# A decoder layer on eight cores: latent product in column halves, keys and values in row halves, the bias by one-row matmuls, keys ahead of queries

## The chip, the cores and the metric

The kernel runs on the 8 cores of one Trainium2 chip. Each core computes one decoder layer for one sequence of 512 tokens with 256 features, without talking to the others. The metric is the device time in microseconds (us) of the slowest core, as the median of several executions. Engines are named as in the profile: PE is TensorE (PEld its weight loads), DVE is VectorE, ACT is ScalarE, POOL is GpSimd, SP is the engine that only issues DMAs here.

## What is computed

The layer has three parts, each followed by a residual add and a layer norm: a linear attention with latent keys and values, a softmax attention over a context of 512 tokens, and a feed-forward part with four experts that share weights up to a low-rank term. The change is in the first part, which the reference states as follows (16 heads of 16 features, latent of R = 64):

```python
q = (x @ Wq + bq).reshape(b, t, H, DH)
kv = ((x @ Wd + bd) @ Wu + bu).reshape(b, t, H, 2 * DH)
k, v = (kv[..., :DH], kv[..., DH:])
q = elu(q) + 1.0
k = elu(k) + 1.0
context = einsum('bthd,bthe->bhde', k, v)
out = einsum('bthd,bhde->bthe', q, context)
k_sum = k.sum(axis=1)
z = 1.0 / (einsum('bthd,bhd->bth', q, k_sum) + 1e-06)
out = out * z[..., None]
return out.reshape(b, t, D) @ Wo + bo
```

All of it is computed in fp32; elu(y) + 1 is made as min(exp(y), 1) + relu(y).

## The kernel before

Each engine has its own program with waits on semaphores written out by hand; the order of instructions in a program is the order in which that engine runs them. P is 128; T = 512 tokens are NT = 4 tiles of 128; D = 256 features are C = 2 chunks of 128. `ps` is the whole of PSUM, 8 banks of 512 fp32 columns; every use of a bank is fixed by hand. A `project` is a product of 512 columns over the two chunks of the features.

The opening runs as follows. SP loads the transposed input `xT` in two halves, then `w_u` (65 rows: the 64 rows of Wu and a row with the bias bu), then waits for the second half of `w_dq` and issues all the other input loads (L368 to L381). ScalarE issues the loads of `w_dq` (Wd and Wq side by side) and of `cols`, which holds the columns of biases (L587 to L589).

TensorE (L1062 to L1098): nine matmuls on a zero tile (`keep_warm`, L1059) into bank 7; the latent product for chunk c=0 (L1044: 64 output rows, all 512 tokens, into bank 0); six more on the zero tile; the latent product for chunk c=1; query chunk 0 (`project`, L1038) into bank 5; then, with the waits for `w_u`, for the latent in SBUF and for VectorE's constants, keys and values (L1075): for each of the four token tiles one product of the 65 rows of `lat` (64 and a row of ones, which brings the bias) with the 512 columns of `w_u`, into banks 1 to 4, keys in the left half of a bank and values in the right; then query chunk 1 into bank 6. When all keys and values are in SBUF (`k_ready`, `v_copied`) it computes the context product (L1084), one bank for each feature chunk (`CTX_BANK`), and when that has been masked by heads, the product of the queries with it (L1094).

ScalarE (L608 to L614): copies the latent product to `lat` with its bias (L610); takes query chunk 0 (`q_parts`: relu, L600, and exp, L601, 512 columns each); the keys of the four token tiles (`k_parts`: relu, L605, and exp, L606, 256 columns each); query chunk 1.

VectorE (L735 to L783): memsets of the zero tile, of the row of ones in `lat` and of columns of ones in `kv`; the sum of query chunk 0 (`q_sum`, L764); for each token tile the copy of the values (`v_copy`, L755) and the sum of the keys (`k_sum`, L759); then the head mask on the context (`ctx_mask`, L776 and L777) for chunk 0, the sum of query chunk 1, the mask for chunk 1.

GpSimd prepares constants until about 15 us and then adds a bias row to `x` (L462) as soon as `x` has landed.

Of the kernel before, what the change touches and what calls it, by code (L numbers as in the profile page):

```python
# [13 lines left out]
P = 128  # L14
ALU = mybir.AluOpType
ACT = mybir.ActivationFunctionType
# [53 lines left out]
def decoder_layer(nc, d):  # L70
    T, D = d["x"].shape
    E, R = d["ffn_A"].shape[:2]
    F = d["ffn_WiT"].shape[1]
    RL = d["attn_Wu"].shape[0] - 1
    NT, C, FC = T // P, D // P, F // P
    ER = E * R
    GC = 32
# [21 lines left out]
    with ExitStack() as ctx:  # L99
# [3 lines left out]
        def sem(name):  # L103
            return ctx.enter_context(nc.semaphore(name))
# [48 lines left out]
        with ExitStack() as early:  # L153
            def sb_early(name, shape, dt=F32):
                return early.enter_context(nc.sbuf_tensor(name, shape, dt))

            w_dq = sb_early("w_dq", [P, C, RL + D])
            w_d, w_q = w_dq[:, :, 0:RL], w_dq[:, :, RL:RL + D]
            w_u = sb_early("w_u", [RL + 1, 2 * D])
            w_o = sb_early("w_o", [P, C, D])  # L160
            w_q2 = sb_early("w_q2", [P, C, D])
            w_k2 = sb_early("w_k2", [P, C, D])
            w_v2 = sb_early("w_v2", [P, C, D])
            x = sb_early("x", [P, NT, D])
            xT = sb_early("xT", [P, C, T])
            x1T = xT
            ctxT = sb_early("ctxT", [P, C, T])
            qT = sb_early("qT", [P, C, T])
            qexp = sb_early("qexp", [P, C, T])
            qf = qexp  # L170
            lat = sb_early("lat", [RL + 1, T])
            q2 = qT
            kexp = sb_early("kexp", [P, NT, D])
            
            kv = sb_early("kv", [P, NT, KV])
            ctxbd = sb_early("ctxbd", [P, C, P + HL])
            zden = sb_early("zden", [P, NT, C, HL])
            pick = [sb_early(f"pick{i}", [P, GH, ROWS], BF16) for i in range(NSPLIT)]
            kf = sb_early("kf", [P, C, T])
            q_part = [sb_early(f"q_part{i}", [P, C, T], BF16) for i in range(NSPLIT)]  # L180
            k_part = [sb_early(f"k_part{i}", [P, C, T], BF16) for i in range(NSPLIT)]
# [34 lines left out]
        w_dq_in = [sem(f"w_dq_in{c}") for c in range(C)]  # L216
        cols_in = sem("cols_in")
        rows_in = sem("rows_in")
        w_u_in = sem("w_u_in")
        x_in = sem("x_in")  # L220
        ctxT_in = sem("ctxT_in")
# [70 lines left out]
        LAST_BANK = (SC[0], SC[1] + 1)  # L292
        HALVES = 2 * NG
        HT = GH // 2 * NT
        CTX_BANK = (7, 5)
        K_BANK = (0, 4)
        V_BANK = (2, OB)
        HALF_BANK = (6, 7, 5)
        PICK_BANK = (OB, 3, 0, 1)
# [60 lines left out]
        @block.sync  # L360
        def _(sp):
            def load(dst, src, signal):
                sp.dma_start(dst, src).then_inc(signal, 16)

            def by_chunk(name):
                return d[name].rearrange("(c p) n -> p c n", p=P)

            for c in range(C):  # L368
                load(xT[:, c, :], xT_v[:, c, :], xT_in[c])
            load(w_u[:, :], d["attn_Wu"], w_u_in)  # L370
            sp.wait_ge(w_dq_in[C - 1], 16)
            load(ctxT[:, :, :], c_v, ctxT_in)
            load(w_k2[:, :, :], by_chunk("xattn_WkT"), w_k2_in)
            load(rows[:, :], d["rows"].partition_broadcast(P), rows_in)
            load(x[:, :, :], x_v, x_in)
            load(w_v2[:, :, :], by_chunk("xattn_WvT"), w_v2_in)
            load(w_o[:, :, :], by_chunk("attn_Wo"), w_o_in)
            load(w_q2[:, :, :], by_chunk("xattn_WqT"), w_q2_in)
            load(loraB[:, :], d["ffn_BT"], loraB_in)
            load(w_o2[:, :, :], by_chunk("xattn_WoT"), w_o2_in)  # L380
            load(w_ga[:, :, :], by_chunk("ffn_WgA"), w_ga_in)  # L381


            def stack_K(c, part, a):
                for t in range(NTERM):
                    if K_PART[t] == part:
                        sp.dma_start(KS[t * DH:(t + 1) * DH, a * HL + c:(a + 1) * HL:C, :],
                                     k_part[part][a * P // 2:(a + 1) * P // 2, c, :]).then_inc(KS_in[C * c + a], 16)

            def stack_Q(c, part, signal, count):  # L390
                sp.wait_ge(signal, count)
                for t in range(NTERM):
                    for a in range(1 - c, 2):
                        if Q_PART[t] == part:
                            sp.dma_start(QS[t * DH:(t + 1) * DH, a * HL + c:(a + 1) * HL:C, :],
                                         q_part[part][a * P // 2:(a + 1) * P // 2, c, :]).then_inc(QS_in[c], 16)

            for c in range(C):
                sp.wait_ge(khi_ready, c + 1)
                stack_K(c, 0, 0)  # L400
                sp.wait_ge(kmid_ready, c + 1)
                stack_K(c, 1, 0)
                sp.wait_ge(klo_ready, c + 1)
                stack_K(c, 2, 0)
                if c == 0:
                    for part in range(NSPLIT):
                        stack_K(c, part, 1)
            stack_Q(0, 0, qhi_ready, 2)
            stack_Q(0, 1, qmid_ready, 2)
            stack_Q(0, 2, qlo_ready, 2)  # L410
            for part in range(NSPLIT):
                stack_K(1, part, 1)
            stack_Q(1, 0, qhi_ready, 3)
            stack_Q(1, 1, qmid_pool, 1)
            stack_Q(1, 2, qlo_pool, 1)

            sp.wait_ge(QS_in[1], 16 * 2 * NTERM)
            sp.wait_ge(mx_free, NT * (GH - 1) + 1)
            sp.wait_ge(V_done, KT)
            load(w_i[:, :].rearrange("p (c n) -> p c n", c=C), by_chunk("ffn_WiT"), w_i_in)  # L420
            load(w_out[:, :].rearrange("p (c n) -> p c n", c=FC), by_chunk("ffn_WoT"), w_out_in)

            sp.wait_ge(setup_pool, SETUP_LORA)
            for t, w in enumerate(K_PART):
                sp.dma_start(lora_k[t * DH:(t + 1) * DH, :], loraB_part[w][:, :]).then_inc(lora_in, 16)

            for h in range(2):
                sp.wait_ge((fin_act, fin_dve)[h], NT // 2)
                sp.dma_start(out_v[:, 2 * h:2 * h + 2, :], fin[:, 2 * h:2 * h + 2, :]).then_inc(out_st, 16)
            sp.wait_ge(out_st, 16 * 2)  # L430
# [152 lines left out]
        def _(act):  # L583
# [16 lines left out]
                nc.scalar.activation(qT[:, c, :], ps[:, bank, :], ACT.Relu, bias=b_q[:, c:c + 1])  # L600
                nc.scalar.activation(qexp[:, c, :], ps[:, bank, :], ACT.Exp, bias=b_q[:, c:c + 1]).then_inc(q_exp, 1)  # L601

            def k_parts(j, bank):
                act.wait_ge(kv_done, j + 1)
                nc.scalar.activation(kv[:, j, 0:D], ps[:, bank, 0:D], ACT.Relu)  # L605
                nc.scalar.activation(kexp[:, j, :], ps[:, bank, 0:D], ACT.Exp).then_inc(k_exp, 1)  # L606

            act.wait_ge(cols_in, 16)  # L608
            act.wait_ge(lat_done, 1)
            nc.scalar.activation(lat[0:RL, :], ps[0:RL, 0, :], ACT.Identity, bias=b_d[0:RL, :]).then_inc(lat_ready, 1)  # L610
            q_parts(0, 5)
            for j in range(NT):
                k_parts(j, 1 + j)
            q_parts(1, 6)  # L614

            def K_high(c):
# [116 lines left out]
        @block.vector  # L733
        def _(dve):
            nc.vector.memset(warm[:, :], 0.0).then_inc(warm_ready, 1)  # L735
            nc.vector.memset(lat[RL:RL + 1, :], 1.0)
            nc.vector.memset(kv[:, :, D:KV].rearrange("p j (c a) -> p j c a", c=C)[:, :, :, P:P + 1], 1.0)\
                .then_inc(setup_dve, 1)

# [10 lines left out]
                nc.vector.tensor_scalar(nmean[k][:, js], mv[k][:, js, 0], -1.0, None, ALU.mult)\  # L750
                    .then_inc(nmean_ready[k], 1)

            def v_copy(j, bank):
                dve.wait_ge(k_exp, j + 1)
                nc.vector.tensor_copy(kv[:, j, D:KV].rearrange("p (c a) -> p c a", c=C)[:, :, 0:P],  # L755
                                      ps[:, bank, D:2 * D].rearrange("p (c a) -> p c a", c=C)).then_inc(v_copied, 1)

# [4 lines left out]
            def q_sum(c):  # L762
                dve.wait_ge(q_exp, c + 1)
                nc.vector.scalar_tensor_tensor(qT[:, c, :], qexp[:, c, :], 1.0, qT[:, c, :], ALU.min, ALU.add)\  # L764
                    .then_inc(qT_ready, 1)


            q_sum(0)
            for j in range(NT):
                v_copy(j, 1 + j)  # L770
                k_sum(j)

            def ctx_mask(c):
                dve.wait_ge(ctx_done, c + 1)
# [259 lines left out]
        def _(pe):  # L1034
# [28 lines left out]
            keep_warm(7, 9)  # L1063
            for c in range(C):
                if c:
                    keep_warm(7, 6)
                pe.wait_ge(w_dq_in[c], 16)
                pe.wait_ge(xT_in[c], 16)
                project_half(0, w_d, xT, slice(0, RL), c, lat_done, RL)
            project(5, w_q, xT, chunk(0), q_done)  # L1070
            pe.wait_ge(w_u_in, 16)
            pe.wait_ge(lat_ready, 1)
            pe.wait_ge(setup_dve, 1)
            for j in range(NT):
                nc.tensor.matmul(ps[:, 1 + j, :], lat[:, chunk(j)], w_u[:, :], start=True, stop=True).then_inc(kv_done, 1)  # L1075
            project(6, w_q, xT, chunk(1), q_done)


# [430 lines left out]
```

## Time and profile before

| | |
|---|---|
| median of 3 runs | 144.08 us (143.97 to 144.33) |
| the profiled execution | 143.97 us |
| its span, slowest core (spans of all cores) | 141.8 us (140.5 to 141.8 us) |
| PE busy | 128.2 us, 90% of the span |
| DVE busy | 99.2 us, 70% |
| ACT busy | 73.0 us, 51% |
| POOL busy | 64.3 us, 45% |
| share of PE in the chain of work that ended last | 70% |

The span runs from the first to the last instruction of a core; the rest of the execution's time lies around it. A busy share is an average over the whole span, while a stage is set by what ends last in it; so the stage of the change is read from the chain and the timeline. Matmuls are pipelined: a line of the timeline gives the start of a group and its length up to the modelled end of its last matmul, and the next matmul can start before that. An fp32 matmul stands in the trace as two records, so that the eight records of L1075 are four matmuls.

### The profile page before, as it was taken

The page shows a single profiled execution, that of the slowest core. Times are in us where ns is not written, and L with a number is a line of the kernel's source. Part 1 is how long each engine was busy: PE and PEld are TensorE (multiplying, and loading weights), DVE is VectorE, ACT ScalarE, POOL GpSimd, SP SyncE. Part 2 cuts the span into 40 slices and gives each one's busy share as a digit, 9 for nine tenths or more (in the row PEclk, how much of TensorE's full clock was granted, in tenths as well). Part 3 has the DMA queues.
Part 4 walks back from the last instruction along what each step waited for, and adds up shares of the span by engine and source line. Part 5 has one row for each costly group of instructions (what it writes and reads, how often), then busy time and mean ns, then how long its engine had stood idle before and what let it go on. Part 6 is the DMA issues. An engine that isn't in the chain of part 4 may idle for free.

```text
span 141.8 us, 2171 instructions; the slowest of 8 cores (140.5 to 141.8 us)
## 1 busy us (share of the span) xinstructions
PE 128.2 (90%) x748; PEld 68.9 (49%) x748; DVE 99.2 (70%) x229; ACT 73.0 (51%) x110; POOL 64.3 (45%) x103
## 2 busy tenths in 40 slices
PE   6999999988899999999999999999979989999900
PEld 2234676755436433322332223326549954799900
DVE  2004576976898998989898974582843939999782
ACT  3017604163267789797779776844073026663030
POOL 6899491544709624256570600000245001999230
PEclk9999999999999999999999999999999999999996
DMA  4549940232232321992000000000000000000003
GB/s 123 156 145 227 299 136 0 74 106 82 96 111 99 107 103 27 295 306 34 0 5 0 0 0 0 5 0 0 0 0 5 2 0 0 0 5 0 0 0 148
DMA packets 8968, 9.55 MB, mean 67 GB/s; under 512 B 2237, under 2 KB 7613, under 8 KB 8958
## 3 DMA queue, kind: packets, MB, share of 16 engines
q1 hardware_dynamic: 8526, 9.09, 21.4%
q10 hardware_dynamic: 432, 0.33, 1.0%
q8 instruction: 6, 0.10, 0.3%
q14 instruction: 4, 0.03, 0.1%
HBM read 5.94 MB, written 0.52 MB: 46 GB/s over the span
## 4 chain that ended last, share of the span: by engine, by line
PE 70%; DVE 18%; ACT 5%; issue 3%; POOL 2%; POOLq 1%; DVEq 0%
PE ps L1232 10%; PE ps L1191 8%; PE ps L1363 8%; PE ps L1220 8%; DVE nm L830 7%; PE ps L1385 7%; PE ps L1059 5%; PE ps L1038 3%; PE ps L1044 2%; PE ps L1075 2%; DVE stats L742 2%; PE ps L1126 2%; PE ps L1256 2%; PE ps L1132 2%; PE ps L1375 2%
## 5 line engine op out<-in xcount | busy, mean ns | idle before, releaser
L830 DVE TENSOR_REDUCE nm<-ps 128x1 f32<-128x512 f32 x64 | 40.7, 685 | 5.1 <-PE ps L1191 5.1
L679 ACT ACTIVATE prob<-ps 128x1024 f32<-128x1024 f32 x32 | 32.1, 1022 | 8.8 <-PE ps L1220 8.3
L1191 PE MATMUL ps<-KS,QS 96*128 96x512 bf16 x64 | 21.9, 381 | 1.9 <-ACT QS L596 1.0
L1220 PE MATMUL ps<-QS,KS 99*128 99x512 bf16 x64 | 18.8, 380 | 0.0
L574 POOL TENSOR_TENSOR hid_part<-prob,hid_part 128x512 fp32r<-128x512 f32 x7 | 11.9, 1737 | 11.5 <-ACT hid_part L596 11.5
L1232 PE MATMUL ps<-prob,V 128*32 128x512 f32 x128 | 16.8, 604 | 0.0
L1191 PEld LDWEIGHTS ps<-KS,QS 96*128 96x128 bf16 x64 | 6.1, 96 | 18.3 <-DVE nm L830 12.0
L468 POOL TENSOR_TENSOR rstd<-vareps,half 128x2 f32<-128x2 f32 x4 | 2.8, 695 | 26.0 <-DVE vareps L748 25.9
L1385 PE MATMUL ps<-w_out_part,hid_part 128*128 128x256 f32 x96 | 12.5, 289 | 0.0
L1363 PE MATMUL ps<-x2T_part,w_i_part 128*128 128x256 f32 (+1 forms) x72 | 12.5, 327 | 0.0
L1385 PEld LDWEIGHTS ps<-w_out_part,hid_part 128*128 128x128 f32 x96 | 12.0, 189 | 0.3
L596 ACT ACTIVATE QS<-ps 3x512 bf16<-3x512 bf16 (+1 forms) x18 | 10.6, 587 | 2.7 <-PE ps L1155 1.8
L1059 PE MATMUL ps<-warm 128*128 128x512 bf16 x32 | 10.1, 450 | 1.2 <-DVE warm L735 1.2
L1363 PEld LDWEIGHTS ps<-x2T_part,w_i_part 128*128 128x128 f32 x72 | 10.2, 190 | 1.2 <-issue 0.2
L764 DVE SCALAR_TENSOR_TENSOR qT<-qexp,qT 128x512 f32<-128x512 f32 x2 | 1.4, 685 | 10.6 <-ACT qexp L601 10.6
L1220 PEld LDWEIGHTS ps<-QS,KS 99*128 99x128 bf16 x64 | 5.6, 98 | 6.2 <-issue 2.6
L1010 DVE TENSOR_TENSOR prob<-prob,O 128x512 f32<-128x512 f32 x8 | 7.8, 972 | 0.3
L526 POOL CAST nm_part<-nm 128x8 bf16<-128x8 f32 x6 | 1.1, 191 | 14.3 <-DVE nm L830 14.3
L596 ACT ACTIVATE hid_part<-prob 128x512 fp32r<-128x512 f32 x7 | 4.4, 633 | 4.9 <-PE ps L1385 3.1
L458 POOL MEMSET KS<- 3x8192 bf16 x1 | 6.9, 6919 | 0.1
L596 ACT ACTIVATE attT<-ps 128x512 f32<-128x512 f32 (+1 forms) x6 | 2.9, 490 | 7.3 <-PE ps L1104 5.5
L1059 PEld LDWEIGHTS ps<-warm 128*128 128x128 bf16 x32 | 3.4, 111 | 6.4 <-issue 3.2
(192 smaller groups left out, 212.0 us busy)
## 6 DMA issues: line engine op xcount, KB each, us to landing
KS<-k_part SPq DMA_DIRECT2D x24, 64.0 KB, 2.6
QS<-q_part SPq DMA_DIRECT2D x18, 64.0 KB, 2.6
w_i<-in_ffn_WiT SPq DMA_DIRECT2D x1, 1024.0 KB, 6.8
w_out<-in_ffn_WoT SPq DMA_DIRECT2D x1, 1024.0 KB, 10.3
xT<-in_xT SPq DMA_DIRECT2D x2, 256.0 KB, 4.4
ctxT<-in_ctxT SPq DMA_DIRECT2D x1, 512.0 KB, 4.9
x<-in_x SPq DMA_DIRECT2D x1, 512.0 KB, 8.3
out<-x SPq DMA_DIRECT2D x2, 256.0 KB, 2.1
```

The source lines that it names most:

```text
L458: step(nc.gpsimd.memset(KS[ROWS:MROWS, :, :], 1.0))
L574: nc.gpsimd.tensor_tensor(hid_part[1][:, f % HID, :], hid[:, f, :], hid_part[0][:, f % HID, :].bitcast(F32), ALU.subtract).then_inc(hid_lo, 1)
L596: return nc.scalar.activation(dst, src, ACT.Copy)
L679: nc.scalar.activation(prob[:, u % PROBS, 2 * i:2 * i + 2, :], ps[:, SC[p % 2]:SC[p % 2] + 2, :], ACT.Exp, scale=SCALE).then_inc(exp_done, 1)
L830: nc.vector.reduce_max(nm[:, g % 2, t, j:j + 1], ps[:, RING_BANK["max", n], :], AX_X, negate=True)\
L1010: nc.vector.tensor_tensor(hid[:, f, :], hid[:, f, :], t2[:, f % 2, :], ALU.add).then_inc(h_ready, 1)
L1059: nc.tensor.matmul(ps[:, bank, :], warm[:, 0:P], warm[:, :], start=True, stop=True)
L1191: nc.tensor.matmul(ps[:, bank, :], QS[0:ROWS, slot(g, j), chunk(t)], KS[0:ROWS, slot(g, j), :], start=True, stop=True).then_inc(mx_done, 1)
L1220: last = nc.tensor.matmul(ps[:, SC[p % 2] + a, :], KS[0:MROWS, head, chunk(kt)], QS[0:MROWS, head, :], start=True, stop=True)
L1232: last = nc.tensor.matmul(ps[32 * j:32 * j + 32, VALUE_BANK[g], :], V[:, kt, GH * g + j, :], prob[:, u % PROBS, j, :], start=(kt == 0), st ...
L1363: nc.tensor.matmul(ps[:, f % Z, ts], w_i_part[w][:, c * F + f * P:c * F + (f + 1) * P], x2T_part[a][:, c, ts], start=(n == 0 and c == 0 an ...
L1385: last = nc.tensor.matmul(ps[:, Z + j // 2, (j % 2) * D:(j % 2 + 1) * D], hid_part[a][:, f % HID, chunk(j)], w_out_part[w][:, f * D:(f + 1 ...
```

## The change

The latent product of each chunk is split into two matmuls of 256 tokens. Both use the same weights; the first writes rows 0 to 63 of bank 0, the second rows 64 to 127, so that `lat` becomes 128 rows by 256 columns: the first half of the tokens in the upper 64 rows, the second half in the lower ones. `w_u` is held twice, once for each half of the rows, and loses its bias row. The bias comes into the four banks ahead of the keys and values: `b_u` holds it in rows 0, 32, 64 and 96, and four matmuls with one row each (a row of a tile of ones as weights) write it into banks 1 to 4 with start=True, stop=False. They stand on TensorE between the two chunks of the latent product, behind two waits (for the load of `b_u` and for the tile of ones), and four of the six matmuls on the zero tile there go. Keys and values are then four matmuls over 64 rows each with start=False, in the order of token tiles 0, 2, 1, 3, so that neighbours use different halves of the rows.

ScalarE and VectorE take keys and values in the same order and ahead of query chunk 0, whose activations and sum move behind them. Since bank 5 is read later now, the second bank of the context product is bank 0. SP has one more load (`b_u`, 8 KB) between `xT` and `w_u`, and `w_u` grows from 130 to 256 KB.

```diff
-            w_u = sb_early("w_u", [RL + 1, 2 * D])
+            w_u = sb_early("w_u", [2 * RL, 2 * D])
+            b_u = sb_early("b_u", [P, 2 * D])
+            ones = sb_early("ones", [P, P])
...
-            lat = sb_early("lat", [RL + 1, T])
+            lat = sb_early("lat", [2 * RL, T // 2])
...
-        CTX_BANK = (7, 5)
+        CTX_BANK = (7, 0)
+        KV_ORDER = (0, 2, 1, 3)
...
+            load(b_u[0:P:P // 4, :], d["attn_bu"], b_u_in)
             load(w_u[:, :], d["attn_Wu"], w_u_in)
...
-            nc.scalar.activation(lat[0:RL, :], ps[0:RL, 0, :], ACT.Identity, bias=b_d[0:RL, :]).then_inc(lat_ready, 1)
+            nc.scalar.activation(lat[:, :], ps[:, 0, 0:T // 2], ACT.Identity, bias=b_d[:, :]).then_inc(lat_ready, 1)
+            for n, j in enumerate(KV_ORDER):
+                k_parts(n, j)
             q_parts(0, 5)
-            for j in range(NT):
-                k_parts(j, 1 + j)
             q_parts(1, 6)
...
-            nc.vector.memset(lat[RL:RL + 1, :], 1.0)
+            nc.vector.memset(ones[:, :], 1.0).then_inc(ones_ready, 1)
...
+            for n, j in enumerate(KV_ORDER):
+                v_copy(n, j, 1 + j)
+                k_sum(j)
             q_sum(0)
-            for j in range(NT):
-                v_copy(j, 1 + j)
-                k_sum(j)
...
             for c in range(C):
                 if c:
-                    keep_warm(7, 6)
+                    keep_warm(7, 2)
+                    pe.wait_ge(b_u_in, 16)
+                    pe.wait_ge(ones_ready, 1)
+                    for j in range(NT):
+                        row = slice(32 * j, 32 * j + 1)
+                        nc.tensor.matmul(ps[:, 1 + j, :], ones[row, :], b_u[row, :], start=True, stop=False)
                 pe.wait_ge(w_dq_in[c], 16)
                 pe.wait_ge(xT_in[c], 16)
-                project_half(0, w_d, xT, slice(0, RL), c, lat_done, RL)
+                for h in range(2):
+                    last = nc.tensor.matmul(ps[h * RL:(h + 1) * RL, 0, tokens(0)], w_d[:, c, :], xT[:, c, tokens(h)],
+                                            start=(c == 0), stop=(c == C - 1), skip_group_check=True)
+                if c == C - 1:
+                    last.then_inc(lat_done, 1)
             project(5, w_q, xT, chunk(0), q_done)
...
-            for j in range(NT):
-                nc.tensor.matmul(ps[:, 1 + j, :], lat[:, chunk(j)], w_u[:, :], start=True, stop=True).then_inc(kv_done, 1)
+            for j in KV_ORDER:
+                half_rows = slice(j // 2 * RL, (j // 2 + 1) * RL)
+                nc.tensor.matmul(ps[:, 1 + j, :], lat[half_rows, chunk(j % 2)], w_u[half_rows, :], start=False,
+                                 stop=True).then_inc(kv_done, 1)
             project(6, w_q, xT, chunk(1), q_done)
```

## Rows read from the trace of the kernel before

**Rows 1.** Spans and mean granted clocks, three of the eight cores:

```profile
core 1: 141.6 us, clock 0.994
core 2: 140.5 us, clock 0.988
core 4: 141.8 us, clock 0.992
```

**Rows 2.** Chain that ended last, 4 to 19 us: start, length, engine, tile, line:

```profile
9.28 1.91 PE ps L1038 x4
11.19 3.44 PE ps L1075 x8
14.63 1.72 PE ps L1038 x4
```

**Rows 3.** Timeline of core 4, TensorE: start, length, line, operation; bracket: idle before, releaser:

```profile
1.25 4.02 PE L1059 MATMUL ps<-warm 128*128 128x512 bf16 x9 [1.25 <-DVE warm L735]
...
5.20 1.67 PE L1044 MATMUL ps<-xT,w_dq 128*64 128x512 f32 x2
...
6.81 1.47 PE L1059 MATMUL ps<-warm 128*128 128x512 bf16 x6
...
8.21 1.07 PE L1044 MATMUL ps<-xT,w_dq 128*64 128x512 f32 x2
...
9.21 1.98 PE L1038 MATMUL ps<-xT,w_dq 128*128 128x512 f32 x4
...
11.03 3.60 PE L1075 MATMUL ps<-w_u,lat 65*128 65x512 f32 x8
...
16.18 2.04 PE L1084 MATMUL ps<-kv 128*128 128x129 f32 x16
...
18.52 2.20 PE L1094 MATMUL ps<-ctxbd,qT 128*128 128x136 f32 x16 [0.30 <-DVE ctxbd L777]
```

**Rows 4.** Timeline of core 4, TensorE's weight loads ahead of the context product:

```profile
16.17 1.86 PEld L1084 LDWEIGHTS ps<-kv 128*128 128x128 f32 x16 [0.65 <-DVE kv L759]
```

**Rows 5.** Timeline of core 4, VectorE on keys and values:

```profile
13.14 0.42 DVE L755 COPY kv<-ps 128x256 f32<-128x256 f32 x1
...
13.80 0.42 DVE L755 COPY kv<-ps 128x256 f32<-128x256 f32 x1
...
15.36 0.42 DVE L755 COPY kv<-ps 128x256 f32<-128x256 f32 x1
...
15.70 0.42 DVE L759 SCALAR_TENSOR_TENSOR kv<-kexp,kv 128x256 f32<-128x256 f32 x1
```

**Rows 6.** Timelines of core 1 (three lines) and core 2 (last line), TensorE:

```profile
9.35 1.98 PE L1038 MATMUL ps<-xT,w_dq 128*128 128x512 f32 x4
...
16.32 2.04 PE L1084 MATMUL ps<-kv 128*128 128x129 f32 x16
18.27 0.93 PE L1094 MATMUL ps<-ctxbd,qT 128*128 128x136 f32 x6
...
17.14 2.09 PE L1094 MATMUL ps<-ctxbd,qT 128*128 128x136 f32 x15
```

**Rows 7.** Timeline of core 4, TensorE, one unit of the value product and the next:

```profile
55.01 1.06 PE L1232 MATMUL ps<-prob,V 128*32 128x512 f32 x8
56.01 0.39 PE L1191 MATMUL ps<-KS,QS 96*128 96x512 bf16 x1
```

**Rows 8.** DMA issues by line: count, KB each, median us from issue to landing:

```profile
xT<-in_xT SPq DMA_DIRECT2D x2, 256.0 KB, 4.4
...
cols<-in_cols ACTq DMA_DIRECT2D x1, 3.5 KB, 5.8
```

**Rows 9.** Timeline of core 4, ScalarE on the first two token tiles of keys:

```profile
12.38 0.38 ACT L605 ACTIVATE kv<-ps 128x256 f32<-128x256 f32 x1
...
12.95 0.38 ACT L605 ACTIVATE kv<-ps 128x256 f32<-128x256 f32 x1
```

**Rows 10.** Timeline of core 4, GpSimd's residual add of a bias row:

```profile
16.83 3.30 POOL L462 TENSOR_TENSOR x<-x,rows 128x256 f32<-128x256 f32 x4 [1.96 <-DMA x<-in_x]
```

## The prediction before the result

> **What bounds the kernel now.** I read the spans of the cores first [rows 1], then the chain of work that ended last, then the timeline of each engine up to the first attention's context product, core by core. The profiled execution took 143.97 us for a span of 141.8 us, so 2.2 us lie around the span; the median of the runs is 144.08, 0.1 above it. All sums below are made against the 141.8 us of core 4 and get 2.2 + 0.1 at the end.
>
> The edit touches only the opening: from the latent product to the start of the context product (L1084). The chain there is TensorE without a gap: query chunk 0 for 1.91 us, keys and values for 3.44, query chunk 1 for 1.72 [rows 2]. In starts on core 4: latent chunk c=0 at 5.20, six warm-up matmuls at 6.81, latent chunk c=1 at 8.21, query chunk 0 at 9.21, keys and values at 11.03, context at 16.18 [rows 3]. VectorE reaches the same point at the same time: its last key sum starts at 15.70 and the weight load of the context product is released by it at 16.17 [rows 4, 5]. So both paths, TensorE's projections and ScalarE's and VectorE's work on keys and values, must become shorter for the context to start earlier. After that point nothing is tied to an absolute time: the first L1094 matmul starts at 18.52, 18.27 and 17.14 us on cores 4, 1 and 2 and the spans are 141.8, 141.6 and 140.5, so 123.3, 123.3 and 123.4 us follow it [rows 1, 3, 6]; on all eight cores the rest is 123.3 to 123.6 (three stand in the rows). What the start gains, the end gains.
>
> **Unit prices.** An fp32 matmul of 512 columns takes 0.86 us at the upper clock (3.44 / 4, [rows 2]): two passes of 0.43. The nine first warm-up matmuls take 4.02 us, 0.43 to 0.45 each, the six later ones 1.40 (6.81 to 8.21), 0.22 to 0.23 each [rows 3]: 512 columns in 0.43 us are 1.2 GHz, in 0.22 us 2.4 GHz. So the first latent chunk (1.61 us to the next start, against 1.00 for the second) still runs at the lower level for most of its length. Two passes at the lower level would be 1.71 us and the change of form behind it 0.14 (the second chunk: 1.00 less 0.86), so the rise falls near 6.35 us on core 4; on core 1, whose query chunk 0 starts 0.14 later [rows 6], by the same working near 6.75. Going into another tile form costs about 0.1: 9.21 + 1.72 = 10.93 against 11.03, and 6 x 0.215 = 1.29 against 1.40 [rows 3].
>
> **Part by part.**
> (1) Latent product in column halves. Two matmuls of 256 columns per chunk, in different halves of the array's columns. The trace has narrow column tiles: the value product L1232 puts four fp32 matmuls of 512 columns in 32-column tiles, eight passes, into 1.00 us from 55.01 to the next start at 56.01 [rows 7], where one after another they would take 3.44. So I take full overlap: 0.43 instead of 0.86 at the upper clock, 0.85 instead of 1.71 at the lower one. The other end, no overlap, is what is paid now.
> (2) Bias by one-row matmuls. Four fp32 matmuls of 512 columns are new, ahead of the second latent chunk, and four of the six warm-up matmuls go. Their weights lie in four different row groups and they write four banks. The trace of before has no row tile. The bounds are 0.86 us (all four beside each other, as in [rows 7]) and 3.44 (one after another); below 0.86 there is nothing, as one alone takes that. I take 0.86 + 0.14, because the column tiles are the nearest thing and they overlap in full.
> (3) New waits on TensorE: b_u_in and ones_ready. Everything on TensorE is queued behind them, and ScalarE's latent copy with it. The ones are a memset of VectorE in place of the lat row's one and are ready by about 2 us. The bias rows are a small load on SP between xT and w_u. xT lands 4.4 us after its issue at 0.8 to 1.2, that is by about 5.7; the latest of the small loads, cols, issued at 1.73, lands 5.8 us later at 7.5 [rows 8]. I take a landing soon after xT's second half, by 6.8, hence no stall, since b_u lies right behind it in the same queue; 7.5 stays as the other end. One more SP issue (0.45 us) and 126 KB more of w_u are hidden: SP next waits for w_dq, and w_u is used 3.5 us later.
> (4) Sum to query chunk 0, core 4. Latent chunk 0: 5.20 + 0.85 + 0.14 = 6.19. Two warm-ups, the first half at the lower clock: 6.70, + 0.11 for the new form. Bias 6.81 to 7.81. Latent chunk 1: 0.43 + 0.14, so query chunk 0 starts at 8.38 instead of 9.21. On core 1 the later rise gives 8.58 instead of 9.35.
> (5) The latent copy has 256 columns instead of 512 and lies wholly beside query chunk 0, as before: nothing.
> (6) Keys and values in row halves, order 0, 2, 1, 3. Two pairs, 2 x 0.86 if the two row halves overlap, 3.44 if not. I take 1.72. They start at 8.38 + 1.72 + 0.10 = 10.20. Query chunk 1 then starts near 12.1 and ends near 13.8, ahead of the keys: TensorE no longer sets the context's start.
> (7) Keys ahead of queries on ScalarE and VectorE. Now the two query activations stand ahead of the first key, which starts at 12.38 although its product was there at 12.05 (11.19 + 0.86, [rows 2, 9]). After the change ScalarE takes the first key 1.1 us after the products start (0.86, the 0.16 by which the chain's pieces lie behind the starts, 11.19 against 11.03, and a release): 11.30. From there VectorE's first copy follows 0.76 us later (12.38 to 13.14), at 12.06. ScalarE needs 0.57 per token tile (12.38 to 12.95), VectorE 0.66 (13.14 to 13.80), so VectorE sets the pace [rows 5, 9]: three more tiles of 0.67, then the last sum 0.34 after its copy and 0.42 long, so 12.06 + 2.01 + 0.76 = 14.83. Context at 14.85 instead of 16.18. What was moved behind, query chunk 0's two activations (2 x 0.59) and its sum (0.7), falls into 13.6 to 15.7 beside the context product and is due only when the mask is done.
> (8) From L1084 to L1094: 2.34 us on core 4, 1.95 on core 1 [rows 3, 6]. On core 4 the small mask operation of VectorE runs into GpSimd's residual add, which starts at 16.83 when x has landed [rows 10]. With the mask near 16.1 to 16.5 it comes before it. I take 1.95, keeping 2.34 as the other end. CTX_BANK's new bank 0 is free by then: nothing.
>
> L1094 would start at 14.85 + 1.95 = 16.80 on core 4; on core 1 the same working gives 15.05 + 1.95 = 17.00. Core 1 would then be among the slowest: 17.00 + 123.35 = 140.35 us of span, 142.5 for the execution, **142.6 us** against the median. On core 4 the 1.7 us are 0.8 from the latent product and the warm-ups against the bias, 0.5 from keys and values in pairs and ahead of the queries, 0.4 from the mask; core 1, which has no such mask delay before, gains 1.3, and the slowest core goes from 141.8 to 140.35.
>
> **Rivals.**
> A. The bias rows land late. If b_u lands as cols does, at 7.5, the bias starts there on every core instead of at 6.8 to 7.0: 0.5 later, **143.1 us**. For it: cols. Against it: the queue order. A mask that still meets GpSimd's add (0.4) ends in the same place.
> B. Row tiles go pass by pass in program order. Each fp32 matmul is two passes that stand next to each other in the program; if only the second of one runs beside the first of the next, four matmuls need five passes, 2.15 us instead of 0.86: 1.3 later at the bias. Keys and values would still feed VectorE fast enough (five passes end 2.15 us after the start, VectorE's last copy begins after 3.9). **143.9 us**. Against it: L1232's eight passes in 1.0 us [rows 7], which in that order would take 2.15.
> The Trainium skill (TensorE: Matmul & The Clock Gate, Part 3, on what overlaps) has matmuls starting and ending strictly in program order, and this rule would give rival B for every tile form. The trace disagrees for column tiles (1.00 us, [rows 7]); for row tiles no row here shows it.
> The same part gives a factor of 3.07 for four row tiles of 512 columns; as an estimate from that figure the bias would cost 3.44 / 3.07 = 1.12 us, and the sum would come out at 142.7.
> C. The other side: row tiles don't overlap at all. Then the bias costs 3.44, 2.6 more, and keys and values 3.44 instead of 1.72: the last tile reaches VectorE's end 5.2 us after the products start (3.60, then 0.05 + 0.76 + 0.76) instead of 4.6, another 0.5. Together 3.1 later: **145.7 us**, 1.1% slower than before. For it: no row of the trace shows two row groups at work together. Against it: the column tiles. It decides from a bias of about 2.4 us on (0.86 + the gain of 1.5).
> D. The start gains, but a later wait eats it, for instance input loads: **144.1 us**. Against it: the constant rest of 123.3 to 123.6 us on cores whose starts differ by 1.4 us.
>
> **How the numbers follow.** Forecast 0.60 (142.0 to 143.0), A 0.14 (143.0 to 143.6), B 0.09, C 0.09, D 0.08. The lower end, 142.0, is the sum without any cost for changes of form (0.5 less). The range 142.0 to 143.9 holds the forecast, A and half of B. About 0.3%, 0.43 us, is what the runs can tell from no change, so faster means below 143.65: the forecast, A and a little of D, 0.76; the same 0.13 (B, most of D); slower 0.11 (C and a part of B and D).
>
> **What would show it.** Right: four L1059-to-bias starts within 0.1 us of each other and the latent product of c=1 about 1.1 us after the first bias; key products of two row halves starting together; the first key activation before any query activation at about 11.3; the context product released by VectorE's key sum near 14.9; L1094 near 17 and 123.4 us from there to the end. Wrong: a gap ahead of the bias matmuls ended by the b_u load (A); bias starts 0.43 apart (B) or 0.86 apart (C); a rest after L1094 longer than 123.6 us (D). The prediction also fails if the clock rises later than 6.8 us on the slowest core, since the opening then runs longer at the lower level.

## The result, and the profile after

The changed kernel is slower: 144.80 us at the median (144.59 and up) against 143.94 for the kernel before in the same rounds, a ratio of 1.007 with an interval of 1.0042 to 1.0097. Forecast were 142.6 us and faster. One of the eight executions, 147.17 us, is over 1.5% above the fastest and counts as slow; such executions are left out of the ratios and of the counts of cores, here and below. The profiled execution took 144.59 us. Its spans and mean granted clocks, four of the eight cores, against [rows 1]:

```profile
core 0: 140.5 us, clock 0.985
core 4: 140.9 us, clock 0.982
core 6: 142.5 us, clock 0.972
core 7: 141.2 us, clock 0.984
```

Seven cores end at 140.3 to 141.2 us, where the eight ended at 140.5 to 141.8 before, and one ends at 142.5. Only the slowest counts. In the seven executions that are compared it is never the same set of cores, but never none: 16 of 56 core spans have a mean granted clock of 0.966 to 0.975 and lengths of 142.0 to 144.0 us, one to four cores in each execution; the other 40 end at 140.1 to 141.6. Below, a core with a mean clock under 0.979 is called fallen. The mean holds more than the opening: every core ends its span at the lower clock (core 0 has 0.50 from 137 us on), and this alone spreads it from 0.982 to 0.994 over the cores whose traces show no fall in the opening. So only a trace shows where a core fell; for the cores without a trace the fall in the opening is read from the mean and the length together.

A core with the steps that were forecast: the timeline of core 0, TensorE (columns as in [rows 3]). Lines are those of the new file: L1064 warm-up, L1076 bias, L1080 latent product, L1043 queries, L1090 keys and values, L1100 context (L1084 before), L1110 (L1094 before).

```profile
6.26 0.71 PE L1064 MATMUL ps<-warm 128*128 128x512 bf16 x2
6.89 1.14 PE L1076 MATMUL ps<-b_u,ones 1*128 1x512 f32 x8
...
7.96 0.65 PE L1080 MATMUL ps<-xT,w_dq 128*64 128x256 f32 x4
...
8.55 1.98 PE L1043 MATMUL ps<-xT,w_dq 128*128 128x512 f32 x4
...
10.46 1.99 PE L1090 MATMUL ps<-w_u,lat 64*128 64x512 f32 x8
...
15.12 2.05 PE L1100 MATMUL ps<-kv 128*128 128x129 f32 x16 [0.76 <-DVE kv L764]
...
17.09 2.09 PE L1110 MATMUL ps<-ctxbd,qT 128*128 128x136 f32 x16
```

Start to start, the bias costs 1.07 us, the second latent chunk 0.59, query chunk 0 1.91, keys and values 1.92, keys to context 4.66, context to L1110 1.97, and 140.5 - 17.09 = 123.4 follow. The context starts at 15.12, where core 4 of the kernel before had 16.18 [rows 3], and TensorE now waits 0.76 us for the last key sum.

The fallen core, the same view of core 6:

```profile
5.64 0.61 PE L1064 MATMUL ps<-warm 128*128 128x512 bf16 x2
...
7.05 1.14 PE L1076 MATMUL ps<-b_u,ones 1*128 1x512 f32 x8 [0.80 <-DMA b_u<-in_attn_bu]
...
8.12 1.03 PE L1080 MATMUL ps<-xT,w_dq 128*64 128x256 f32 x4
...
9.08 3.26 PE L1043 MATMUL ps<-xT,w_dq 128*128 128x512 f32 x4
...
12.27 1.99 PE L1090 MATMUL ps<-w_u,lat 64*128 64x512 f32 x8
...
17.19 2.05 PE L1100 MATMUL ps<-kv 128*128 128x129 f32 x16 [1.03 <-DVE kv L764]
```

The bias starts no later than on the other cores (6.35 to 7.63 over the eight). But ahead of it TensorE stands idle for 0.80 us, and behind it the latent chunk takes 0.96 instead of 0.59 and query chunk 0 takes 3.19 instead of 1.91: 0.37 + 1.28 = 1.65 us. What the clock did is in the table by stretches of core 6 (us, busy share and count of each engine, granted clock, DMA share, GB/s):

```profile
6.00:7.00 1.00, 0.25 (x2) 0.00 (x0) 0.00 (x0) 0.00 (x0) 0.81 (x4) 1.00 0.67 221
7.00:8.00 1.00, 0.95 (x8) 0.31 (x8) 0.00 (x0) 0.00 (x0) 0.94 (x2) 1.00 0.18 37
8.00:9.00 1.00, 1.00 (x8) 0.20 (x4) 0.00 (x0) 0.00 (x0) 1.00 (x1) 0.63 0.61 205
9.00:10.00 1.00, 1.00 (x3) 0.50 (x2) 0.00 (x0) 0.47 (x1) 1.00 (x1) 0.50 1.03 388
...
11.00:12.00 1.00, 1.00 (x3) 0.28 (x1) 0.00 (x0) 0.00 (x0) 1.00 (x1) 0.66 1.04 132
12.00:13.00 1.00, 1.00 (x5) 0.49 (x6) 0.00 (x0) 0.00 (x0) 1.00 (x1) 1.00 0.89 213
```

The granted clock falls to 0.50, that is from 2.4 to 1.2 GHz, at about 8.3 us, soon after the one-row matmuls, and is back at 1.00 at about 11.7 (by the shares 0.63 and 0.66 of their stretches), though TensorE has no gap from 7.05 on. On core 0 it stays at 1.00. In the chain of core 6 (start, length, engine, tile, line) the bias load now stands ahead of everything, and the pieces behind it are the long ones:

```profile
1.72 5.29 DMA b_u<-in_attn_bu
...
7.05 1.14 PE ps L1076 x8
8.19 0.96 PE ps L1080 x4
9.15 3.19 PE ps L1043 x4
```

The four bias rows, 8 KB together, take 5.3 us from issue to landing, near the 5.8 of cols in [rows 8]. On six of the eight cores TensorE waits for them ahead of the bias, 0.19 to 0.80 us; of these six only the core with the longest wait fell.

A smaller loss comes from where this core arrives. Its last key sum meets GpSimd's residual add (timeline of core 6, VectorE and GpSimd):

```profile
16.13 3.96 POOL L467 TENSOR_TENSOR x<-x,rows 128x256 f32<-128x256 f32 x4 [1.24 <-DMA x<-in_x]
...
16.45 0.68 DVE L764 SCALAR_TENSOR_TENSOR kv<-kexp,kv 128x256 f32<-128x256 f32 x1
```

It takes 0.68 us instead of the 0.42 of [rows 5] and of the three sums before it: the 0.26 by which keys to context is 4.92 here.

### The profile page after: what moved, and what is told of

Its sections match the earlier page's. It is cut to its first block, busy times and chain, and to the rows that moved or that the text cites. A ratio compares the mean times of both kernels' runs of the same rounds, so it can differ in the third digit from the quotient of the medians.

```text
span 142.5 us, 2186 instructions; the slowest of 8 cores (140.3 to 142.5 us)
## 1 busy us (share of the span) xinstructions
PE 127.2 (89%) x753; PEld 68.3 (48%) x756; DVE 99.1 (70%) x229; ACT 72.5 (51%) x110; POOL 65.1 (46%) x103
## 4 chain that ended last, share of the span: by engine, by line
PE 61%; DVE 24%; DMA 4%; ACT 4%; issue 3%; POOL 2%; SPq 1%; POOLq 1%; DVEq 0%
DVE nm L835 12%; PE ps L1248 10%; PE ps L1379 8%; PE ps L1207 7%; PE ps L1401 7%; PE ps L1236 7%; DMA b_u<-in_attn_bu 4%; PE ps L1043 2%; DVE stats L747 2%; PE ps L1272 2%; PE ps L1148 2%; PE ps L1391 2%; POOL rstd L473 1%; PE ps L1100 1%; PE ps L1385 1%
## 5 line engine op out<-in xcount | busy, mean ns | idle before, releaser
L760 DVE COPY kv<-ps 128x256 f32<-128x256 f32 x4 | 1.7, 420 | 12.8 <-ACT kexp L611 12.8
L1064 PE MATMUL ps<-warm 128*128 128x512 bf16 x25 | 8.3, 464 | 1.4 <-DVE warm L740 1.2
L1012 DVE SCALAR_TENSOR_TENSOR O<-ps,att 128x512 f32<-128x512 f32 x8 | 5.4, 680 | 0.2 <-PE ps L1391 0.2
```

The costliest lines, as they stand in the source:

```text
L1064: nc.tensor.matmul(ps[:, bank, :], warm[:, 0:P], warm[:, :], start=True, stop=True)
```

## The experiments

Two causes stood against each other. The wait: an idle TensorE ahead of the bias lets the clock fall. The rows: one-row matmuls don't hold the clock up, whatever stands ahead of them (R2 where an expectation numbers it). Between them lies that it takes both.

**e1_fill_wait.** Six warm-ups instead of two fill most of the wait.

```diff
-                    keep_warm(7, 2)
+                    keep_warm(7, 6)
```

> The changed kernel with six warm-up matmuls instead of two ahead of the wait for the bias rows, so that TensorE works through nearly all of that wait. In the changed kernel 16 of 56 core runs show a mean granted clock of about 0.972 and a span of 142 us or more, one to four cores in each execution; the others end at 140.1 to 141.3 us. Theory I (the idle wait of up to 0.8 us takes the clock away): no core or nearly none falls any more, the slowest core is one with a late landing of the bias rows or a late clock rise, about 141.3 us of span, 143.4 us. Theory R (the one-row matmuls do not count as work for the clock, whatever is ahead of them): cores fall as before in most executions, 144.8 us.

Measured: 144.05 us against 144.17, ratio 0.9983 (0.9965 to 1.0001); 0 of 96 core spans fallen. Core 6, TensorE:

```profile
5.66 1.47 PE L1064 MATMUL ps<-warm 128*128 128x512 bf16 x6
...
7.49 1.14 PE L1076 MATMUL ps<-b_u,ones 1*128 1x512 f32 x8 [0.36 <-DMA b_u<-in_attn_bu]
...
9.14 1.98 PE L1043 MATMUL ps<-xT,w_dq 128*128 128x512 f32 x4
```

With the same one-row matmuls and a short wait the clock holds. The 143.4 us of the expectation are missed, since where the rows had landed early the four warm-ups delay the bias: its starts are now 7.18 to 8.14. The latest is core 3, the slowest, where the clock rises late and the six warm-ups take 1.95 us.

**e2_rows32.** The bias matmuls run over 32 rows, 31 of them zero; their work in columns and their time are the same. The rows are zeroed by VectorE, and the load waits for that.

```diff
+            sp.wait_ge(ones_ready, 1)
             load(b_u[0:P:P // 4, :], d["attn_bu"], b_u_in)
...
+            nc.vector.memset(b_u[:, :], 0.0).then_inc(ones_ready, 1)
...
-                        row = slice(32 * j, 32 * j + 1)
+                        row = slice(32 * j, 32 * j + 32)
```

> The changed kernel with bias matmuls of 32 rows instead of one (the other 31 rows of each group of the bias tile are zeros), same number, same columns, same wait. Theory I (idle wait): the wait is unchanged, so one to four cores in each execution still fall to the lower clock, 144.8 us. Theory R (one-row matmuls): with all rows in use no core falls, 141.2 to 141.4 us of span, 143.4 us. A time between with fewer falls would say that both count.

Measured: 143.58 us, ratio 0.9951 (0.9933 to 0.9969); 0 of 64 core spans fallen. Core 0, TensorE, and then its clock by stretches:

```profile
7.27 1.14 PE L1078 MATMUL ps<-b_u,ones 32*128 32x512 f32 x8 [1.15 <-DMA b_u<-in_attn_bu]
...
8.92 1.98 PE L1045 MATMUL ps<-xT,w_dq 128*128 128x512 f32 x4
```

```profile
6.00:7.00 1.00, 0.12 (x1) 0.00 (x0) 0.00 (x0) 0.00 (x0) 0.81 (x4) 1.00 0.73 233
...
8.00:9.00 1.00, 1.00 (x9) 0.28 (x5) 0.00 (x0) 0.00 (x0) 1.00 (x1) 1.00 0.80 78
9.00:10.00 1.00, 1.00 (x3) 0.52 (x4) 0.00 (x0) 0.47 (x1) 1.00 (x1) 1.00 1.02 283
```

The wait is longer than core 6's 0.80 us and nothing falls, so the wait alone is not the cause. The expectation for the rows had 143.4 us.

**e3_bias_after_q0.** The bias matmuls and their two waits move behind query chunk 0, when the rows have long landed.

```diff
-                    (waits for b_u_in and ones_ready, four one-row matmuls)
...
             project(5, w_q, xT, chunk(0), q_done)
+            (the same waits and matmuls)
             pe.wait_ge(w_u_in, 16)
```

> The changed kernel with the four bias matmuls and their two waits behind query chunk 0 instead of ahead of the second latent chunk, where the rows have long landed. TensorE's work is the same; only a wait of at most some 0.3 us for the second half of the input is left ahead of the second latent chunk. Theory I: no falls, and the opening no longer waits for the bias rows: query chunk 0 near 7.6, keys near 10.5, context near 15.1 on every core, span 140.6, 142.9 us. Theory R: the one-row matmuls still stand in the stream, so some cores fall, 144 to 145 us.

Measured: 143.23 us, ratio 0.9935 (0.9912 to 0.9957), faster than both kernels; 0 of 48 core spans fallen. Core 3, one of the two slowest:

```profile
7.22 0.65 PE L1075 MATMUL ps<-xT,w_dq 128*64 128x256 f32 x4
...
7.81 1.98 PE L1043 MATMUL ps<-xT,w_dq 128*128 128x512 f32 x4
...
9.72 1.14 PE L1084 MATMUL ps<-b_u,ones 1*128 1x512 f32 x8
...
10.79 1.99 PE L1090 MATMUL ps<-w_u,lat 64*128 64x512 f32 x8
...
15.45 2.05 PE L1100 MATMUL ps<-kv 128*128 128x129 f32 x16 [0.76 <-DVE kv L764]
...
17.70 1.51 PE L1110 MATMUL ps<-ctxbd,qT 128*128 128x136 f32 x10 [0.19 <-DVE ctxbd L782]
```

The same one-row matmuls, without a wait and with a full-size product ahead, cost 1.07 us and nothing else. On core 0 of this kernel TensorE waits 1.09 us for w_dq ahead of the second latent chunk, over all 128 rows, and that doesn't make the clock fall either:

```profile
7.26 0.65 PE L1075 MATMUL ps<-xT,w_dq 128*64 128x256 f32 x4 [1.09 <-DMA w_dq<-in_attn_Wdq]
```

**e4_order_only.** The kernel before with one part of the change alone: keys ahead of queries on ScalarE and VectorE (and the bank that goes with it).

```diff
-        CTX_BANK = (7, 5)
+        CTX_BANK = (7, 0)
...
-            q_parts(0, 5)
             for j in range(NT):
                 k_parts(j, 1 + j)
+            q_parts(0, 5)
...
-            q_sum(0)
             for j in range(NT):
                 v_copy(j, 1 + j)
                 k_sum(j)
+            q_sum(0)
```

> The kernel before with one part of the change alone: keys and values ahead of query chunk 0 on ScalarE and VectorE (and bank 0 for the second context product). Theory of the prediction: TensorE's own projections end at 16.18 us on core 4 of the kernel before and set the context's start just as the key sums do, so this part alone gains nothing, 143.9 us within 0.3%. Rival: the key sums alone set the start and it gains 0.3 to 0.5 us, 143.5.

Measured: 144.16 us, ratio 0.9996 (0.998 to 1.0011). Core 0, TensorE:

```profile
14.46 1.88 PE L1038 MATMUL ps<-xT,w_dq 128*128 128x512 f32 x4
...
16.18 2.04 PE L1084 MATMUL ps<-kv 128*128 128x129 f32 x16
```

The order alone gives nothing: query chunk 1 ends at the context's start on TensorE (14.46 + 1.72 = 16.18), as in [rows 3].

**e5_rows1_twice.** e1 with the one-row bias matmuls twice (the second pass writes the same sums again).

```diff
-                    for j in range(NT):
+                    for k, j in enumerate((*range(NT), *range(NT))):
...
-                        (the matmul with stop=False)
+                        (the matmul with stop=k < NT)
```

> Six warm-up matmuls ahead of the wait (as in the filled kernel, where no core fell) and the four one-row bias matmuls made twice, so some 2.1 us of one-row matmuls with next to no idle time around them. The second set costs 1.0 us by itself: 144.05 + 1.0 = 145.1 us. Theory R2 (one-row matmuls count for the clock like idle time, and in the changed kernel the wait and they add up): cores fall to the lower clock again although nothing is idle, mean granted clock about 0.972 on several cores, 1.7 us more on those, 146.5 us or more. Rival I2 (an idle wait is needed, the one-row matmuls only help): no falls, 145.1 us.

Measured: 144.85 us, ratio 1.005 (1.0031 to 1.007); 1 of 80 core spans fallen. In the profiled execution, core 0 first, then core 4, TensorE:

```profile
7.03 2.00 PE L1076 MATMUL ps<-b_u,ones 1*128 1x512 f32 x16
...
9.54 1.98 PE L1043 MATMUL ps<-xT,w_dq 128*128 128x512 f32 x4
```

```profile
7.56 2.00 PE L1076 MATMUL ps<-b_u,ones 1*128 1x512 f32 x16 [0.75 <-DMA b_u<-in_attn_bu]
...
10.07 2.88 PE L1043 MATMUL ps<-xT,w_dq 128*128 128x512 f32 x4
```

Core 4, its clock by stretches:

```profile
11.00:12.00 1.00, 1.00 (x3) 0.34 (x1) 0.00 (x0) 0.00 (x0) 1.00 (x1) 0.51 1.12 219
```

Two microseconds of one-row matmuls behind a busy TensorE don't make the clock fall, so the rows alone are not the cause either. The one core that fell (143.9 us, 0.977) is the one with a wait of 0.75 us ahead of them. Its clock is at 0.50 from 11.0 to 14.4 us: the fall comes 1.5 us after the one-row matmuls have given way to the latent product at 9.49, where on core 6 above it came 0.2 us after (8.3 against 8.12). What sets its moment stays open.

**e8_rows32_twice.** The twin of e5 with 32 rows, zeroed and loaded as in e2.

```diff
...
-                        row = slice(32 * j, 32 * j + 1)
+                        row = slice(32 * j, 32 * j + 32)
...
```

> The partner of the run with the one-row matmuls made twice: the same stream, but each bias matmul over 32 rows (31 of them zeros). R2: no core falls, 145.1 us. I2: no core falls either, 145.1 us. If cores fall here too, short or narrow-tiled matmuls of any height take the clock away and R2 is wrong.

Measured: 144.93 us, ratio 1.0059 (1.0039 to 1.0079); 0 of 48 core spans fallen. The second pass costs the same as with one row, so e5's loss is the added work and not the clock.

**e6_q_first.** e3 with the queries ahead of the keys again on ScalarE and VectorE.

```diff
+            q_parts(0, 5)
             for n, j in enumerate(KV_ORDER):
                 k_parts(n, j)
-            q_parts(0, 5)
...
```

> The kernel with the bias behind query chunk 0 (143.23 us), with query chunk 0 ahead of the keys on ScalarE and VectorE again, as in the kernel before. There query chunk 0 ends near 9.4 to 9.7 us and the first key product near 11.4 to 11.9, so its two activations (1.2 us) fit in between. Theory: the order is worth nothing there, 143.2 us within 0.3%. Rival: VectorE's sum of the queries or a late first key pushes the key sums back by 0.3 to 0.6 us, 143.6 or more.

Measured: 143.29 us, ratio 0.9952 (0.9935 to 0.997), beside e3's 0.9935 (0.9912 to 0.9957). Core 0, ScalarE:

```profile
10.27 0.68 ACT L606 ACTIVATE qexp<-ps,cols 128x512 f32<-128x512 f32 x1
11.81 0.38 ACT L610 ACTIVATE kv<-ps 128x256 f32<-128x256 f32 x1 [0.86 <-PE ps L1090]
```

With the bias between query chunk 0 and the keys ScalarE is done with the queries 0.86 us before the first key product, so the order is worth nothing there. What it is worth in the changed kernel itself, where the keys follow at once, wasn't tried.

**e7_no_warm.** e3 without the two warm-ups between the latent chunks.

```diff
-                    keep_warm(7, 2)
```

> The kernel with the bias behind query chunk 0 (143.23 us), without the two warm-up matmuls between the two latent chunks. Theory: the second latent chunk then starts when its input has landed, 6.3 to 7.3 us, instead of 6.8 to 7.3, worth 0 to 0.3 us, 143.0 us, and no core falls. Rival: with up to 1 us idle ahead of the second latent chunk the clock rises later or falls on some cores, 144 us or more.

Measured: 144.33 us, ratio 0.9969 (0.9935 to 1.0003), which settles nothing: five of nine compared executions took 142.96 to 143.38, four 144.16 to 144.96, with one to three cores at 142.4 to 142.8. Six of these seven cores have mean clocks of 0.991 to 0.993, far above the two cores whose traces show a fall (0.972 and 0.977); the seventh has 0.981, which leaves a fall open. A clock that first rises later would look like the six; no trace shows such an execution, so that is argued and not shown.

The profiled execution (142.98 us) adds to e2 and e3. On four of its cores TensorE waits 1.01 to 1.75 us ahead of the second latent chunk, and the clock stays at 1.00 on all of them up to 136 us. The longest, core 3:

```profile
7.02 0.65 PE L1073 MATMUL ps<-xT,w_dq 128*64 128x256 f32 x4 [1.75 <-DMA w_dq<-in_attn_Wdq]
```

**e9_bias_first_rows1, e10_bias_first_rows32.** The bias at the very start, in place of four of the nine first warm-ups, with the rows loaded by GpSimd ahead of all else; one row and 32 rows (zeroed by GpSimd).

```diff
-            keep_warm(7, 9)
+            keep_warm(7, 5)
+            (waits for b_u_in and ones_ready, four bias matmuls)
             for c in range(C):
...
-                    (the same waits and matmuls between the chunks)
```

> The kernel with the bias behind query chunk 0 (143.23 us), but the four one-row bias matmuls stand at the very start instead, in place of four of the nine first warm-up matmuls, and the bias rows come by a load that GpSimd issues first of all. If the rows land by 3.5 us the bias takes 1.9 us at the lower clock and ends before the first input lands at 5.2, and the 1.1 us that it costs on the path of the other kernel are gone. Theory R3 (one-row matmuls bring the clock little, as in the changed kernel): the clock rises later on part of the cores, whose latent product and query chunk then run at the lower level, and the gain is lost: 143.2 us or more. Rival: the rise is not touched, query chunk 0 near 7.4, keys near 9.4, L1110 near 16.3, 142.2 us.

> As the run with the one-row bias at the very start, with 32 rows for each bias matmul (31 of them zeros, from a memset of GpSimd ahead of its load). The memset brings the rows some 1 us later, so the bias may end up to 1 us after the first input has landed. R3: the clock rises as early as in the kernel before, and only that delay counts against the 1.1 us saved: 142.2 to 143.2 us, and not slower than the run with one row. Rival: no difference between one row and 32 rows but the later landing, so it is up to 1 us slower than the run with one row.

Measured: 149.09 us, ratio 1.0357 (1.0306 to 1.0407), and 148.60, ratio 1.0317 (1.0286 to 1.0347). The times of both expectations missed, because the rows landed only at 6.7 to 8.0 us in e9, where their load is issued first, and at 7.4 to 8.1 in e10. What still compares is the way up of the clock after the long wait, core 0 of e9 and core 3 of e10:

```profile
7.05 2.09 PE L1073 MATMUL ps<-b_u,ones 1*128 1x512 f32 x8 [3.48 <-DMA b_u<-in_attn_bu]
...
12.14 2.62 PE L1043 MATMUL ps<-xT,w_dq 128*128 128x512 f32 x4
```

```profile
7.95 2.09 PE L1075 MATMUL ps<-b_u,ones 32*128 32x512 f32 x8 [4.38 <-DMA b_u<-in_attn_bu]
...
12.38 1.98 PE L1045 MATMUL ps<-xT,w_dq 128*128 128x512 f32 x4
```

At the lower level both forms take the same 2.09 us. But 5.09 us after the first one-row matmul query chunk 0 still runs partly at the lower level, on all eight cores (2.62 to 3.48 us), while 4.31 to 5.09 us after the first 32-row one it runs at the upper level on six of eight. So in these two traces the rows matter for the rise too. Two of the 40 core spans of e9 are fallen (0.976 and 0.978, the slowest of their executions) and none of the 32 of e10; no trace has those two, so where they fell is not known.

**Together.** A wait of up to 1.15 us ahead of 32-row matmuls, or of up to 1.75 us ahead of full-size ones: no fall. One-row matmuls for up to 2.0 us without a wait, or behind one of 0.19 to 0.40: no fall in the traces. One-row matmuls right behind a wait of 0.75 or 0.80 us: a fall, in the two traces that have it. So in these runs neither the wait nor the one-row matmuls alone take the clock down, and taking either away (e1, e2, e3) takes the fall away. The changed kernel itself was not run again beside these experiments; e5's core 4 shows that falls occur in that set of runs too. Three things stay open: how much of the one makes up for how much of the other, what sets the moment of the fall, and whether a core with both falls every time.

## Why the prediction was wrong, step by step

On the slowest core (6) the forecast for core 1 misses by 142.5 - 140.35 = 2.15 us of span. By its terms, measured less forecast, start to start:

| term | forecast | core 6 | difference |
|---|---|---|---|
| bias starts | 7.01 (core 1) | 7.05 | 0.04 |
| bias, step (2) | 1.00 | 1.07 | 0.07 |
| latent c=1, step (1) | 0.57 | 0.96 | 0.39 |
| query chunk 0 to keys | 1.82 | 3.19 | 1.37 |
| keys to context, steps (6), (7) | 4.65 | 4.92 | 0.27 |
| context to L1110, step (8) | 1.95 | 1.97 | 0.02 |
| the rest | 123.35 | 123.34 | -0.01 |

**The step that failed** is (3), "hence no stall". It put the landing "soon after xT's second half, by 6.8"; the rows landed at up to 7.6 us, on core 6 at 7.0, so the place right behind xT in the queue was no promise and cols in [rows 8] was the row to go by. A stall was priced only as rival A, as a later start (0.5 us), and here lies the larger error: all steps behind it took the upper clock as kept. The text named a late rise as a danger and never a fall. The row that would have asked the question was there, six warm-ups ahead of the second latent chunk in [rows 3], four of which the change takes away; I counted them as time saved and not as what keeps TensorE busy ahead of a wait. Measured against core 0, the fall costs 1.65 us (0.37 + 1.28) of the 2.15. The 0.11 that the prediction gave to a slower kernel stood on rivals B, C and D; the kernel became slower by none of them.

**Rival A** happened in part: six cores show its sign, a gap ended by the load, but the bias starts at 6.35 to 7.63 and not at 7.5 on every core. Without a fallen core, core 7 (7.63) would set the end at 141.2, by estimate some 143.3 us with the 2.1 around the span, close to A's 143.1. It isn't the time measured, because the fall comes on top.

**Rivals B and C fell.** Four row tiles, eight passes, took 1.07 us where one after another they would take 3.44 and by rival B 2.15; keys and values took 1.92 on core 0, which fits pairs that overlap (1.72 and a change of form) and not 3.44. The Trainium skill (TensorE: Matmul & The Clock Gate, Part 3) has matmuls start and end in program order; on multi-pass matmuls in four row tiles the 1.07 us contradict it as rival B read it. Whether the order fails or B's premise that the two passes of a matmul stand next to each other, the 1.07 us don't tell. The factor of 3.07 that the same part gives made 1.12 us by estimate, nearer to 1.07 than the 1.00 of step (2).

**Rival D fell** on the core that sets the time: 123.34 us follow L1110 there, as before. Over the eight cores it is 123.3 to 124.0; its sign, more than 123.6, shows on cores 2 and 4 (140.7 - 16.92 = 123.8 and 140.9 - 16.94 = 124.0), which end early enough not to count.

**The steps on the products hold where the clock does.** e3 has the parts without the fall: core 3 reaches L1110 at 17.70 where 17.00 was forecast for the slowest core. Of the 0.70, 0.23 lie ahead of query chunk 0 (7.81 against 8.58 less the bias's 1.00: two warm-ups still at the lower level, the late rise that the prediction warned of), 0.16 in the bias and the change of form behind the queries (1.07 and 1.91 against 1.00 and 1.82), 0.01 from keys to context, and 0.30 in step (8): 2.25 instead of 1.95, nearer to its other end. So step (8) was undersized on that core. That TensorE no longer sets the context's start (step (6)) holds: on core 3 it waits 0.76 us for the last key sum. Of step (7), "0.5 from keys and values in pairs and ahead of the queries", e4 shows that the order alone gives nothing, and e6 that it gives nothing with the bias in front of the keys; there the gain is that of the pairs. In the changed kernel the two were not taken apart.

## What to carry to other kernels

A wait on TensorE has two prices: the idle time, and what the clock does with the matmuls behind it; where those use few rows, look at the granted clock by stretches and not only at the gap. Filler matmuls ahead of a wait can be part of what holds the clock (e1), so count what their removal uncovers, put few-row work behind full-size products, and place it where its small load has long landed. With eight cores and the slowest one counting, an event that hits about one core in four (16 of 56) was paid in each of the seven executions.

## What the runs showed of the hardware that was not expected

- A fall of the clock with TensorE busy again: 0.50 granted from about 8.3 to 11.7 us on core 6, after a wait of 0.80 us and 1.07 us of one-row matmuls; 32-row matmuls of the same length behind 1.15 us hold it. The Trainium skill (TensorE: Matmul & The Clock Gate, Part 1, HAM oscillation) tells of a matmul kernel that falls back to the lower clock at each of its waits for a DMA. Core 6 agrees in that it falls behind such a wait (0.80 us); e2's 1.15 and e7's 1.75 us without a fall show that the matmuls behind the wait count too.
- The granted clock column shows falls and not the state before the first rise. The stretch of core 0 of e9 in which four bias matmuls take 2.09 us instead of 1.14 has 1.00:

```profile
8.00:9.00 1.00, 1.00 (x8) 0.00 (x0) 0.00 (x0) 0.00 (x0) 0.94 (x2) 1.00 0.62 84
```

- An 8 KB load issued at 1.7 us among the large ones takes 5.3 us to land on core 6, and 5.4 to 6.7 over the cores when GpSimd issues it first of all (e9).
- VectorE's sum of two operands takes 0.68 us (core 6) and 0.99 us (e4, core 4) instead of 0.42 when GpSimd's residual add starts beside it; that the add is the reason is argued from the times.
